# Expert rows gathered two at a time with 20 ahead, and four buffers for the tile results

## The edit

The ring of row buffers has 24 places in place of 32. 20 gathers in place of 32 are issued ahead of the scatters, and a gather waits until the one two before it has landed, in place of eight before it. The other 27 gathers are issued behind two of three scatters (after scatters 0, 1, 3, 4, ..., 39), in place of 15 behind every second one. The tile results have four buffers and four landing semaphores in place of two; a scatter that doesn't open an expert now waits for the landing of scatter s-5 in place of s-3.

```diff
--- before.py
+++ after.py
@@ -1454,8 +1454,10 @@
         def sem(name):
             return phase.enter_context(nc.semaphore(name))
 
-        NX = 32
-        ROWS_SEM = 8
+        NX = 24
+        AHEAD = 20
+        IN_FLIGHT = 2
+        NY = 4
         LATE = B - EARLY_SHARED
         w_gu = sb("w_gu", [P, NE, KD, 2 * EH], F32)
         w_dn = sb("w_dn", [P, NE, EH // P, D], F32)
@@ -1486,7 +1488,7 @@
         sgt = sb("sgt", [P, 2, EH], F32)
         ht = sb("ht", [P, 2, EH], F32)
         hTt = sb("hTt", [P, 2, EH // P, P], F32)
-        yt = sb("yt", [P, 2, D], F32)
+        yt = sb("yt", [P, NY, D], F32)
         bank = [phase.enter_context(nc.psum_tensor(f"ebank{i}", [P, 512], F32)) for i in range(8)]
 
         w_in = sem("w_in")
@@ -1501,7 +1503,7 @@
         y_full = sem("y_full")
         y_read = sem("y_read")
         chain2 = sem("chain2")
-        xr_in = [sem(f"xr_in{i}") for i in range(ROWS_SEM)]
+        xr_in = [sem(f"xr_in{i}") for i in range(IN_FLIGHT)]
         xT_full = sem("xT_full")
         xT_read = sem("xT_read")
         gu_full = sem("gu_full")
@@ -1511,7 +1513,7 @@
         hT_read = sem("hT_read")
         yt_full = sem("yt_full")
         yt_read = sem("yt_read")
-        sum_out = [sem(f"sum_out{i}") for i in range(2)]
+        sum_out = [sem(f"sum_out{i}") for i in range(NY)]
         rows_out = sem("rows_out")
         landings_ready = sem("landings_ready")
         apart = sem("apart")
@@ -1535,14 +1537,14 @@
                     sp.dma_start(o[b], acc[:, b * QT:(b + 1) * QT, :]).then_inc(rows_out, 16)
                 sp.wait_ge(landings_ready, 1)
                 for s in range(1, TILES):
-                    last = sum_out[(s - 1) % 2]
-                    if s <= 2:
+                    last = sum_out[(s - 1) % NY]
+                    if s <= NY:
                         sp.wait_ge(last, 16)
                     else:
                         sp.wait_ge(last, sp.value_load(landings[0:1, s:s + 1], min_val=16, max_val=8 * TILES))
                     sp.sem_inc(apart, 1)
-                for i in range(2):
-                    sp.wait_ge(sum_out[i], 16 * ((TILES + 1 - i) // 2))
+                for i in range(NY):
+                    sp.wait_ge(sum_out[i], 16 * ((TILES + NY - 1 - i) // NY))
 
             @block.gpsimd
             def _(pool):
@@ -1551,7 +1553,7 @@
                 pool.iota(iota_p[:, :], [[0, 1]], base=0, channel_multiplier=1,
                           allow_small_or_imprecise_dtypes=True).then_inc(consts, 1)
                 pool.memset(table[:, :, :], NOWHERE).then_inc(consts, 1)
-                pool.iota(landed[0:1, 1:TILES + 2], [[16, (TILES + 1) // 2], [0, 2]], base=0, channel_multiplier=0,
+                pool.iota(landed[0:1, 1:TILES + 2], [[16, (TILES + 1) // NY], [0, NY]], base=0, channel_multiplier=0,
                           allow_small_or_imprecise_dtypes=True).then_inc(consts, 1)
                 for t in range(TT - QT, TT):
                     for k in range(2):
@@ -1566,25 +1568,27 @@
                 pool.wait_ge(token_ready, 1)
 
                 def rows(s):
-                    if s >= ROWS_SEM:
-                        pool.wait_ge(xr_in[s % ROWS_SEM], 16 * (s // ROWS_SEM))
+                    if s >= IN_FLIGHT:
+                        pool.wait_ge(xr_in[s % IN_FLIGHT], 16 * (s // IN_FLIGHT))
                     if s >= NX:
                         pool.wait_ge(xT_full, s - NX + 1)
                     pool.indirect_dma_start(xr[:, s % NX, :], None, tokens_of,
-                                            bass.IndirectOffsetOnAxis(token[:, s:s + 1], 0)).then_inc(xr_in[s % ROWS_SEM], 16)
-
-                for s in range(NX):
+                                            bass.IndirectOffsetOnAxis(token[:, s:s + 1], 0)).then_inc(xr_in[s % IN_FLIGHT], 16)
+
+                for s in range(AHEAD):
                     rows(s)
+                gathered = AHEAD
                 pool.wait_ge(rows_out, 16 * B)
                 for s in range(TILES):
                     if s:
                         pool.wait_ge(apart, s)
                     pool.wait_ge(yt_read, s + 1)
                     pool.indirect_dma_start(sums, bass.IndirectOffsetOnAxis(home[:, s:s + 1], 0),
-                                            yt[:, s % 2, :], None, bounds_check=SLOTS - 1, oob_is_err=False,
-                                            compute_op=ALU.add).then_inc(sum_out[s % 2], 16)
-                    if s % 2 == 0 and NX + s // 2 < TILES:
-                        rows(NX + s // 2)
+                                            yt[:, s % NY, :], None, bounds_check=SLOTS - 1, oob_is_err=False,
+                                            compute_op=ALU.add).then_inc(sum_out[s % NY], 16)
+                    if s % 3 < 2 and gathered < TILES:
+                        rows(gathered)
+                        gathered += 1
 
             @block.scalar
             def _(act):
@@ -1602,9 +1606,9 @@
                     if s >= 2:
                         n = s - 2
                         act.wait_ge(yt_full, n + 1)
-                        if n >= 2:
-                            act.wait_ge(sum_out[n % 2], 16 * (n // 2))
-                        act.activation(yt[:, n % 2, :], bank[6 + n % 2][:, 0:D], ACT.Identity,
+                        if n >= NY:
+                            act.wait_ge(sum_out[n % NY], 16 * (n // NY))
+                        act.activation(yt[:, n % NY, :], bank[6 + n % 2][:, 0:D], ACT.Identity,
                                        scale=gate[:, n:n + 1]).then_inc(yt_read, 1)
 
             @block.tensor
@@ -1646,7 +1650,7 @@
                             turn_table()
 
                 def turn_rows(s):
-                    pe.wait_ge(xr_in[s % ROWS_SEM], 16 * (s // ROWS_SEM + 1))
+                    pe.wait_ge(xr_in[s % IN_FLIGHT], 16 * (s // IN_FLIGHT + 1))
                     if s >= 2:
                         pe.wait_ge(xT_read, s - 1)
                     for k in range(KD):
```

## The program it belongs to

```python
# xf: 2048 rows of 256, 16 experts, each row goes to its best two
logits = jnp.einsum('btc,ec->bte', x, router_w)
top_vals, top_idx = jax.lax.top_k(logits, 2)
gates = jax.nn.sigmoid(top_vals)
w_full = zeros((N, 16)).at[arange(N)[:, None], top_idx].add(gates)
gu = jnp.einsum('nc,ech->neh', xf, gate_up_w)      # 256 -> 2 x 256
gate, up = jnp.split(gu, 2, axis=-1)
out_all = jnp.einsum('neh,ehc->nec', silu(gate) * up, down_w)
moe = jnp.einsum('ne,nec->nc', w_full, out_all)
return x + moe + shared                            # shared: a dense gated FFN
```

## Baseline

| what | value |
| --- | --- |
| median of three runs | 1384.18 us |
| the profiled execution: its own time, its span | 1385.56 us, 1383.7 us |
| mean granted TensorE clock | 0.973 |
| TensorE matmul busy in the span | 1264.5 us, 91% |
| GpSimd, the 47 scatters (L1583): busy, idle just before them | 73.6 us, 55.9 us |
| of that idle time, ended by SyncE's release | 30.5 us |
| ScalarE, scaling of tile results (L1607): idle before, ended by a landed scatter | 90.1 us |

### One profiled run, no edit

One profiled execution on the slowest core, in us unless ns is written; L12 is line 12 of the kernel. 1 busy time (PEld: TensorE's weight loads), 2 busy tenths in 40 slices (PEclk: granted clock), 3 DMA queues, 4 the chain that ended last, 5 costly groups with the idle time before them and its releaser, 6 DMA issues. The chain is left out here.

```text
span 1383.7 us, 18252 instructions
## 1 busy us (share of the span) xinstructions
PE 1264.5 (91%) x5694; PEld 571.7 (41%) x5694; DVE 890.0 (64%) x2045; ACT 661.3 (48%) x1243; POOL 523.6 (38%) x731
## 2 busy tenths in 40 slices
PE   7799989989999999999999999999899879999996
PEld 4232332423343224453453444444242334665654
DVE  5888789788887885458557567468768423233332
ACT  2345455566555654546546556456656541112222
POOL 4444251163312411326217227226423122566655
PEclk9799999999999999999999999999999999999999
DMA  8473422424330333033123123114522004934331
GB/s 248 144 241 85 137 69 79 122 70 143 111 107 25 107 92 107 17 92 107 47 62 107 47 62 108 46 62 123 138 85 48 17 16 137 336 92 58 53 42 13
DMA packets 113216, 131.53 MB, mean 95 GB/s; under 512 B 17017, under 2 KB 93305, under 8 KB 112867
## 3 DMA queue, kind: packets, MB, share of 16 engines
q1 hardware_dynamic: 102867, 119.91, 29.6%
q0 software_dynamic: 10256, 10.45, 4.5%
HBM read 83.25 MB, written 48.40 MB: 95 GB/s over the span
## 5 line engine op out<-in xcount | busy, mean ns | idle before, releaser
L1288 DVE TENSOR_REDUCE Mx<-bank 128x1 f32<-128x512 f32 x512 | 338.8, 685 | 206.8 <-PE bank L1022 204.8
L904 ACT ACTIVATE prob<-bank 128x512 f32<-128x512 f32 x576 | 332.1, 594 | 257.2 <-PE bank L1048 255.5
L1048 PE MATMUL bank<-QS,KS 99*128 99x512 bf16 x768 | 298.0, 389 | 37.1 <-ACT prob L904 18.4
L1022 PE MATMUL bank<-KS,QS 96*128 96x512 bf16 x768 | 298.3, 390 | 14.3 <-DVE Mx L1285 8.2
L1061 PE MATMUL bank<-prob,V 128*17 128x512 f32 x1536 | 208.0, 614 | 0.7 <-ACT prob L904 0.7
L904 ACT ACTIVATE prob<-prob 128x512 f32<-128x512 f32 x192 | 120.9, 630 | 158.0 <-DVE prob L1299 157.1
L1048 PEld LDWEIGHTS bank<-QS,KS 99*128 99x128 bf16 x768 | 74.9, 98 | 232.5 <-ACT prob L904 129.2
L1022 PEld LDWEIGHTS bank<-KS,QS 96*128 96x128 bf16 x768 | 76.1, 99 | 124.2 <-issue 48.7
L1285 DVE CUSTOM_DVE_ANT_0 bank<-bank,ff_h 128x512 f32<-128x512 f32 x128 | 87.9, 696 | 22.2 <-PE bank L1022 21.7
L741 POOL TENSOR_SCALAR parts<-rest 128x512 bf16<-128x512 f32 x47 | 29.1, 620 | 185.1 <-DVE rest L1248 184.5
L1583 POOL DMA_INDIRECT out<-yt,home x47 | 73.6, 1566 | 55.9 <-SPq L1543 30.5
(11 more groups left out here) (180 smaller groups left out, 1835.8 us busy)
## 6 DMA issues: line engine op xcount, KB each, us to landing
stack_scr<-parts SPq DMA_DIRECT2D x48, 384.0 KB, 2.6
QS<-stack_scr SPq DMA_DIRECT2D x47, 384.0 KB, 4.0
KS<-stack_scr SPq DMA_DIRECT2D x47, 384.0 KB, 5.0
stack_scr<-parts SPq DMA_DIRECT2D x48, 256.0 KB, 2.9
w_gu<-in_gate_up SPq DMA_DIRECT2D x16, 512.0 KB, 10.6
stack_scr<-parts SPq DMA_DIRECT2D x48, 128.0 KB, 2.9
cT<-in_ctxT SPq DMA_DIRECT2D x8, 512.0 KB, 5.7
w_dn<-in_down SPq DMA_DIRECT2D x16, 256.0 KB, 11.3
```

The lines of the kernel that those rows point to most:

```text
L904: act.activation(prob[:, u % NP_, j, :], src, ACT.Exp, scale=CAST).then_inc(exp_done, 1)
L1022: pe.matmul(m, QS[0:STACK, h, qt * P:(qt + 1) * P], KS[0:STACK, h, :], start=True, stop=True).then_inc(s_full, 1)
L1048: pe.matmul(bankT[e % NT][:, :], KS[0:ROWS, h, kt * P:(kt + 1) * P], QS[0:ROWS, h, :], start=not on_pe, stop=True).then_inc(t_full, 1)
L1288: dve.tensor_reduce(dst, b, AX.X, ALU.max).then_inc(s_read, 1)
```

## Timing with the edit

Change in run time: +0.92%.

The changed kernel takes 1396.73 us, the median of ten runs (1395.45 to 1398.47); the kernel before takes 1383.72 us on the same chip. The ratio is 1.0092 with a 95% interval of 1.0081 to 1.0103: slower by 13.0 us, and above the forecast range of 1383 to 1395 us.

A forecast was written before the change was run, and what follows sets the result against it. GpSimd's descriptor writing was taken to bound the expert stage: 128.4 us of steps plus 19.6 us of gathers gives 148 in place of 143.8, plus 4 us; first scatter 0 to 2 and late rows 0 to 1 more: 1389 us, range 1383 to 1395.

The forecast's parts named there:

- the added gathers: Expert stage on GpSimd: a gather between two scatters adds 1.31 us to a plain step, 19.6 us after the change.
- the waits for a landed scatter: Expert stage on GpSimd: 16 steps that open a new expert wait for the scatter before to land, about 4.5 us each.
- the late rows: End of the expert stage: the last gather, after scatter 39, may keep TensorE waiting, plus 0 to 1 us.
- The count of gathers in plain steps: Between scatters on GpSimd: 7 of 15 gathers before (9 us) and 15 of 27 after (19.6 us) fall in plain steps.
- The first scatter, 0 to 2 us later: Start of the scatters: 20 early gathers, two in flight, have the last issued at about 1230 to 1233: plus 0 to 2 us.
- the slower way that I named: Early gathers hold the first scatter by 4 us and last rows come 2 us late: 1394 us; chance of slower 0.35.
- The stalls for a tile result: Between scatters in the kernel before: 6 us of stalls for a tile result, which four buffers should take away.
- TensorE's floor of 139 us: Expert stage: a tile costs TensorE about 3.02 us unhindered, 139 us in all, so at most 5 us can be won.

## Looking back

### Why the prediction was wrong

I forecast 1389 us, 5 us more than before, as the likeliest case; it came to 1396.7 us, 13 us more. That the added gathers cost GpSimd time was right, and so was their price. Two other terms of the sum were too small: the waits for a landed scatter, taken as unchanged, and the late rows.

Below, a step is the time from the start of one scatter to the start of the next. It is a plain one (1.88 us) where the next scatter waits for nothing, and a landing wait where the next one may go only when the last has landed.

**The main cause.** In the expert stage GpSimd writes the descriptors of every scatter and every gather in turn, and the scatters set the end. A gather that stands in a plain step costs 1.31 us; one that stands in a landing wait costs almost nothing. The change issues 27 gathers beside the scatters in place of 15, by a rule (two of three scatters) that takes no note of the waits, so that 14 in place of 6 stand in plain steps: 10.5 us. Besides, landing waits add 4.1 us and late rows 3.4 us, and the four result buffers take about 6.1 us of stalls away; within rounding these are the 11.85 us by which the 46 steps grew, and the rest of the 13 us is that the stage started later. The proof is the changed kernel with the same 27 gathers moved under the waits, two at a time: 1375.3 us, 0.78% faster than the kernel before where the change was 0.92% slower. That move also ends the late rows. With these alone ended, by one gather behind each of the scatters 0 to 26, the 46 steps still take 151.7 us, against 155.6 in the changed kernel and 136.0 with the gathers under the waits.

**The count of gathers in plain steps, taken at 7 before and 15 after.** The trace has 6 and 14: the gather ahead of scatter 19 is hidden in both kernels, as this scatter too waits for a landing, a short one of 2.7 us (the step is 3.54 us with the gather and 3.56 us without). The difference of eight, 10.5 us, held.

**The first step that failed: the landing waits, taken at 16 of 4.5 us in both kernels.** They grew by 4.1 us. Unseen were the words `if s <= NY` in SyncE's loop. They make the scatters 1 to NY, the number of result buffers, wait for the one before without regard to the expert, so four buffers add that wait to scatter 3: 4.51 us, against 1.88 us when the changed gathers run with two buffers. All five kernels with four buffers have it, at 4.5 to 4.7 us. This is 2.6 us of the 4.1. Another 1.2 us is the next step, 5.60 us, as scatter 3 took 4.8 us to land; in the other kernels this step is 4.4 to 4.8 us, so it is put down to the profiled execution and not to the change. A step of 5.40 us, to scatter 36, looks like a cost of the change and is none: the one ahead of it took 3.77 us, and the two together 9.17 us, against 9.21 us (4.80 and 4.41) before.

**The second step that failed: the late rows, taken at 0 to 1 us.** With fewer gathers ahead, the last rows are asked for behind scatters 36, 37 and 39, and I let TensorE wait at most 1 us for them. It waits 11.8 us in all for gathered rows, 5.9 us of it for the rows of tile 44 alone, and the last six scatters take 14.7 us where six plain steps are 11.3: 3.4 us. The last gather starts at 1373.61, 139.6 us after the first scatter; by the step costs that I had used it would have been some 4 us earlier, and the one for tile 44 likewise, but their place is fixed to a scatter, and the scatters were late by then. With one gather behind each of the scatters 0 to 26 the last six steps take 11.15 us, and the first forty stay at 140.5: 3.6 us for late rows, nothing for their place otherwise.

**The first scatter, 0 to 2 us later.** It starts 1.7 us later, but not for the reason that I gave: the first early gather already starts 2.15 us later. Two gathers in flight end the early 20 at 1228.9, and the first scatter starts 5.11 us after that, released by ScalarE's first result. With eight in flight the last early gather starts at 1216.28, the first scatter still waits for its tile, and the kernel takes 1395.6 us; a difference of a microsecond or two from the change is not resolved. Of the slower way that I named, the half in which early gathers hold the first scatter did not happen; the other half, late last rows, did, and cost 3.4 us where I had 2.

**The stalls for a tile result, 6 us that four buffers should take away.** Right, in kind and size: these stalls are 3.8 us before over the first forty steps and 2.2 us over the last six, and over the first forty nothing is left of them. Four buffers with the gathers almost as before (31 ahead) take 1381.6 us, 0.25% less than before. But in the changed kernel they buy nothing that can be measured: the changed gathers take a ratio of 1.0082 with two buffers and 1.0092 with four, and the intervals overlap. With two, the first forty steps have 2.0 us of such stalls, and with four the added wait at scatter 3 costs 2.6 us.

**TensorE's floor of 139 us, from which at most 5 us could be won.** Too high: with the gathers under the waits its results take 134.6 us from first to last, as the last two follow at 1.3 and 0.9 us, and the 46 steps are 7.8 us shorter than in the kernel before. No part of the miss comes from this.

"DMA: Bandwidth & Descriptors" in the Trainium skill (Rules for kernel authors) has it that an accumulating DMA reads its destination and writes it later, and that one must wait for the earlier one's semaphore where both touch the same bytes; that is why the waits at the first tile of an expert, which can share rows with the tile before, cannot be dropped. No run here dropped one. Its section "Anatomy of one DMA" fits a transfer by GpSimd as 2.0 us plus bytes over 436 GB/s, an estimate of 2.3 us for the 128 KB of a gather; the trace of the kernel before has more, a median of 2.8 us from 1210 on and of 5.8 us from 1188 to 1198, beside weight loads and output stores that move 369 GB/s.

What stays open: why scatter 3 took 4.8 us to land; why one of the steps to scatters 35 and 36 is 0.9 us longer than its landing explains (the first of the two before, the second after); and 2 us or so of run to run shift in where the stage starts.

### What to carry to other kernels

Where one engine issues both the transfers that a stage waits for and others, price each of the others by the gap that it stands in: nothing under a landing wait, its whole issue time (1.31 us here) between two that could follow at once. Put the transfers that can go at any time into the waits, and count them in order of time, since a transfer tied to a late one is late as well. More result buffers only let the side that isn't the bottleneck run ahead: read first which engine's step sets the pace. And where a change replaces a constant, look for every bound that hangs on it, as here the wait of the first NY scatters.

### What the runs showed of the hardware

GpSimd needs 1.55 to 1.64 us to write the descriptors of an accumulating scatter of 128 rows and 0.94 to 1.02 us for a gather of 128 rows, with 0.30 us between two; neither changes with the number in flight. A step that waits for a landing takes the landing (mostly 3.4 to 4.0 us, and 2.7 to 3.1 us for a few scatters) and some 0.8 us more. Two gathers under such a wait leave the step at 4.5 to 4.8 us (5.0 once, where the landing took 4.2 us), and the scatters land as fast beside the moved gathers (median 3.8 us) as in the kernel before (3.7 us). With two early gathers in flight in place of eight, the median landing of the same 20 is 3.1 us in place of 5.2 us, with no gain that was measured: the first scatter waits for its tile's result in either case.
